# Neighbours' mean, last layernorm, nibble features, four pipelines and output joined in three chunks; pipeline results transposed, 32 columns wide

## The edit

The mean and the nibble unit become one block, `mean_and_nibbles`; `node_products` keeps the two products ahead of the mean. TensorE issues the ten blocks of the mean whole for blocks 0 to 6 and in two halves for 7 to 9, with the features and the first two units (chunk 0, pipelines 0 and 1) placed between them; the units of chunks 1 and 2 follow behind the mean. VectorE averages, normalizes and decodes by chunk. The sum of `x` and its normalized rows moves to GpSimd, by block. The features of both pipelines and positions stand in four strips of 32 columns, so that one transpose per block turns all of them. The third layer now holds 32 columns of W[2] as weights (RESULT to RESULT + 31) and streams the hidden values; its result is transposed, gets its bias on ScalarE and is turned back by TensorE. The stores follow by chunk. The diff is cut to its core:

```diff
--- before.py
+++ after.py
-def neighbour_mean(k):
+def node_products(k):
...
-        with ExitStack() as c3:
...
-def nibble_unit(k):
+ROW = 32
+def mean_and_nibbles(k):
...
+    UNITS = [(ci, pipe) for ci in range(NCH) for pipe in range(2)]
...
+        featT = k.sbuf("featuresT", [P, 2, BANK], F32, c)
+        w0 = k.sbuf("pipe_w0", [P, GE_DIM], F32, c)
+        yT = k.sbuf("pipe_yT", [P, 2, BANK], F32, c)
...
+                for b0, nb in COLS:
+                    of = slice(b0, b0 + nb)
+                    sp.wait_ge(x_summed, b0 + nb)
+                    sp.dma_start(rows(k.out)[:, of, 0:OUTPUT_LO], k.x[:, of, 0:OUTPUT_LO]).then_inc(stored, 16)
+                    sp.dma_start(rows(k.out)[:, of, OUTPUT_HI:D], k.x[:, of, OUTPUT_HI:D]).then_inc(stored, 16)
+                for n, of in enumerate((slice(0, COLS[0][1]), slice(COLS[0][1], NB))):
+                    sp.wait_ge(final, n + 1)
+                    sp.dma_start(rows(k.out)[:, of, OUTPUT_LO:OUTPUT_HI], k.x[:, of, OUTPUT_LO:OUTPUT_HI]
+                                 ).then_inc(stored, 16)
+                sp.wait_ge(stored, 16 * (2 * NCH + 2))
...
+                for b in range(NB):
+                    gp.wait_ge(xn_set, b + 1)
+                    gp.tensor_tensor(k.x[:, b, :], k.x[:, b, :], k.xn[:, b, :], ALU.add).then_inc(x_summed, 1)
...
+                def mean(b, d0, d1):
+                    if d0 == 0 and b >= 2:
+                        pe.wait_ge(meaned, b - 1)
+                    for d in range(d0, d1):
+                        last = pe.matmul(sum_ps[b % 2][0:NP, :], pairs[:, d, b * NP:(b + 1) * NP], beta[:, d, :],
+                                         start=(d == 0), stop=(d == NB - 1))
+                    if d1 == NB:
+                        last.then_inc(summed, 1)
+                def features(ci):
+                    b0, nb = COLS[ci]
+                    pe.wait_ge(feat_set, ci + 1)
+                    if ci:
+                        pe.wait_ge(feat_in, ci)
+                    else:
+                        pe.wait_ge(inv_set, 1)
+                    for i in range(nb):
+                        last = pe.transpose(tr_ps[:, i * NP:(i + 1) * NP],
+                                            feat[:, b0 + i].rearrange("p r n -> p (r n)"), k.ident[0:NP, 0:NP])
+                    last.then_inc(feat_turned, 1)
+                def first(u, m):
+                    ci, pipe = UNITS[u]
+                    pe.wait_ge(feat_in, ci + 1)
+                    for pos in range(2):
+                        n, r = 4 * u + 2 * m + pos, ROW * (2 * pipe + pos)
                         if n >= 2:
+                            pe.wait_ge(h1_in, n - 1)
+                        pe.matmul(l1_ps[pos][0:GH, 0:width(ci)], w0[r:r + 4, m * GH:(m + 1) * GH],
+                                  featT[r:r + 4, ci % 2, 0:width(ci)], start=True, stop=True).then_inc(firsts, 1)
+                def second(u, pos):
+                    ci, pipe = UNITS[u]
+                    pe.wait_ge(h1_in, 4 * u + 4)
                     for m in range(2):
+                        n = 4 * u + 2 * pos + m
+                        if n >= 2:
+                            pe.wait_ge(h2_in, n - 1)
                         for kk in range(2):
+                            last = pe.matmul(l2_ps[m][0:GH, 0:width(ci)], w1[:, pipe, kk, m * GH:(m + 1) * GH],
+                                             h1[:, u % 2, pos, kk, 0:width(ci)], start=(kk == 0), stop=(kk == 1))
+                        last.then_inc(seconds, 1)
+                def third(u):
+                    ci, pipe = UNITS[u]
+                    pe.wait_ge(h2_in, 4 * u + 4)
+                    if pipe == 0 and ci:
+                        pe.wait_ge(y_in, ci)
+                    for pos in range(2):
+                        r = ROW * (2 * pipe + pos)
                         for kk in range(2):
+                            last = pe.matmul(y_ps[r:r + ROW, 0:width(ci)], w2[:, pipe, kk, RESULT:RESULT + ROW],
+                                             h2[:, u % 2, pos, kk, 0:width(ci)], start=(kk == 0), stop=(kk == 1))
+                    last.then_inc(thirds, 1)
+                def back(ci):
+                    pe.wait_ge(y_in, ci + 1)
+                    if ci < 2:
+                        pe.wait_ge(meaned, NB - 1 + ci)
+                    else:
+                        pe.wait_ge(picked, 1)
+                    for i in range(COLS[ci][1]):
+                        last = pe.transpose(sum_ps[ci % 2][0:NP, i * P:(i + 1) * P], yT[:, ci % 2, i * NP:(i + 1) * NP],
+                                            k.ident[:])
+                    last.then_inc(turned_back, 1)
+                pe.wait_ge(ones_set, 1)
+                for b in range(NB):
+                    last = pe.matmul(tr_ps[0:NP, 2 * b:2 * b + 2], edges_of[:, b * NP:(b + 1) * NP], ones[0:NP, :],
+                                     start=True, stop=True)
+                last.then_inc(counted, 1)
+                HALF = NB // 2
+                for b in range(6):
+                    mean(b, 0, NB)
+                features(0)
+                mean(6, 0, NB)
+                pe.wait_ge(w_loaded, LOADS)
+                first(0, 0)
+                mean(7, 0, HALF)
+                first(0, 1)
+                mean(7, HALF, NB)
+                second(0, 0)
+                second(0, 1)
+                first(1, 0)
+                mean(8, 0, HALF)
+                third(0)
+                first(1, 1)
+                mean(8, HALF, NB)
+                second(1, 0)
+                second(1, 1)
+                mean(9, 0, HALF)
+                third(1)
+                mean(9, HALF, NB)
+                features(1)
+                first(2, 0)
+                back(0)
+                first(2, 1)
+                for u in range(2, len(UNITS)):
+                    more = u + 1 < len(UNITS)
+                    if u == 3:
+                        features(2)
+                    second(u, 0)
+                    if more:
+                        first(u + 1, 0)
+                    if u == 4:
+                        back(1)
+                    second(u, 1)
+                    if more:
+                        first(u + 1, 1)
+                    third(u)
+                back(2)
...
+                def results(ci):
+                    act.wait_ge(thirds, 2 * ci + 2)
+                    act.activation(yT[:, ci % 2, 0:width(ci)], y_ps[:, 0:width(ci)], ACT.Identity, bias=b2[:]
+                                   ).then_inc(y_in, 1)
+                root(0)
+                features_in(0)
+                act.wait_ge(w_loaded, LOADS)
+                hidden1(0, 0)
+                hidden1(0, 1)
+                hidden1(1, 0)
+                root(1)
+                hidden1(1, 1)
+                results(0)
+                features_in(1)
+                hidden1(2, 0)
+                hidden1(2, 1)
+                root(2)
+                hidden1(3, 0)
+                hidden1(3, 1)
+                features_in(2)
+                hidden1(4, 0)
+                hidden1(4, 1)
+                results(1)
+                hidden1(5, 0)
+                hidden1(5, 1)
+                results(2)
...
+                def averaged(b):
+                    vec.wait_ge(summed, b + 1)
+                    vec.scalar_tensor_tensor(k.x[:, b, :], sum_ps[b % 2][0:NP, :], inv[:, b:b + 1], k.x[:, b, :],
+                                             ALU.mult, ALU.add).then_inc(meaned, 1)
+                    vec.wait_ge(meaned, b + 1)
+                    ch.mark(vec.bn_stats(stats[:, b, :], k.x[:, b, :]))
+                def normed(ci):
+                    b0, nb = COLS[ci]
...
+                    for b in blocks:
+                        vec.tensor_scalar(k.xn[:, b, :], k.x[:, b, :], mv[:, b, 0:1], rstd[:, b:b + 1],
+                                          ALU.subtract, ALU.mult).then_inc(xn_set, 1)
...
+                def picks(ci):
+                    b0, nb = COLS[ci]
+                    vec.wait_ge(turned_back, ci + 1)
+                    view = sum_ps[ci % 2][0:NP, 0:nb * P].rearrange("p (b i o n) -> p b i o n", b=nb, i=2, o=2)
+                    for pipe, on_p in enumerate((add_on, sub_on)):
+                        ch.mark(vec.tensor_tensor(y[:, b0:b0 + nb, pipe], view[:, :, pipe, :, 0:2],
+                                                  on_p[:, b0:b0 + nb].unsqueeze(2).unsqueeze(3)
+                                                  .broadcast_to([NP, nb, 2, 2]), ALU.mult))
+                    ch.wait()
+                    vec.sem_inc(picked, 1)
+                def outputs(b0, b1):
...
+                vec.wait_ge(feat_cleared, 1)
+                for b in range(4):
+                    averaged(b)
+                normed(0)
+                for b in range(4, 8):
+                    averaged(b)
+                vec.wait_ge(w_loaded, LOADS)
+                hidden2(0, 0)
+                hidden2(0, 1)
+                normed(1)
```

(161 more changed lines are left out.)

117 lines of the change are left out of this document (31 added, 86 removed).

## The computation

```python
# x: (1250, 512)
alpha, beta = ln(x) @ wc, ln(x) @ wn
sums = segment_sum(beta[dst], src);  counts = segment_sum(1, src)
x = x + alpha + sums / counts[:, None] + bias

h = ln(x)
# four features per node and position pos = 0, 1: two decoded nibbles and two opcode columns of h
for W, b in ((Wa, ba), (Ws, bs)):            # two pipelines, two positions each
    y = relu(relu(f @ W[0] + b[0]) @ W[1] + b[1]) @ W[2] + b[2]    # 160 wide
m_add, m_sub = ...                            # from columns 0 to 2 of h
y = where(m_add, y_add, where(m_sub, y_sub, f))
out = x + h
out[:, 128:144] += 2 * one_hot(round(y[0, RESULT])) * active
out[:, 144:160] += 2 * one_hot(round(y[1, RESULT])) * active
out[:, 160] += carry(y[1, CARRY_OUT]) * active
```

## Where the time went without the edit

| | us |
|---|---|
| median of three runs | 3380.38 |
| the profiled execution's own time | 3379.42 |
| span of the profiled execution | 3377.7 |
| TensorE busy in the span | 2947.4 (87%) |
| VectorE busy in the span | 2101.9 (62%) |
| ScalarE busy in the span | 1848.4 (55%) |
| GpSimd busy in the span | 1389.0 (41%) |
| mean granted TensorE clock | 0.943 of full speed |

### Profiler output for the unedited kernel

How to read it: one execution, slowest core, us unless ns; L and a number is a source line. 1 busy time by engine, 2 the same in 40 slices (tenths; PEclk the granted TensorE clock), 3 DMA queues, 4 the chain that set the end, 5 groups by cost and what they waited for, 6 DMA issues and landing times. The chain is left out here.

```text
span 3377.7 us, 36033 instructions
## 1 busy us (share of the span) xinstructions
PE 2947.4 (87%) x8129; PEld 1273.4 (38%) x8129; DVE 2101.9 (62%) x3312; ACT 1848.4 (55%) x4924; POOL 1389.0 (41%) x1531
## 2 busy tenths in 40 slices
PE   3988887899998799998799999699999999969888
PEld 1322333333334333334333333344444544434334
DVE  7888864888884699885588887544555131251121
ACT  4666644899994799994799996322222211100010
POOL 5777740777770577772377774001111000020000
PEclk9999998999999999999899999898999889989955
DMA  6777751777771677772477775101000101000000
GB/s 202 210 211 210 211 144 35 242 207 207 210 210 34 206 210 210 210 207 77 160 210 205 210 210 172 44 0 28 16 16 16 64 13 37 25 28 0 5 27 4
DMA packets 153436, 417.44 MB, mean 124 GB/s; under 512 B 38038, under 2 KB 46689, under 8 KB 152934
## 3 DMA queue, kind: packets, MB, share of 16 engines
q0 software_dynamic: 109632, 358.78, 36.6%
q1 hardware_dynamic: 42265, 53.83, 5.1%
q10 hardware_dynamic: 1338, 2.62, 0.2%
HBM read 393.76 MB, written 16.75 MB: 122 GB/s over the span
## 5 line engine op out<-in xcount | busy, mean ns | idle before, releaser
L696 POOL DMA_INDIRECT gathered_rows<-node_table,src_i x1368 | 1295.4, 947 | 737.9 <-DMA node_table<-xe 308.1
L962 PE MATMUL sum_ps<-gathered_rows,one_hot_dst 128*128 128x512 f32 x2736 | 1335.8, 607 | 100.7 <-DVE gathered_rows L725 42.5
L725 DVE SCALAR_TENSOR_TENSOR gathered_rows<-we_ps,weight_neg,gathered_rows 128x512 f32<-128x512 f32 x1368 | 975.5, 746 | 171.2 <-DMA gathered_rows<-node_table,src_i 114.3
L962 PEld LDWEIGHTS sum_ps<-gathered_rows,one_hot_dst 128*128 128x128 f32 x2736 | 482.1, 190 | 614.6 <-issue 544.4
L885 ACT ACTIVATE dst_distance<-iota_dst,dst_neg 128x128 f32<-128x128 f32 x1368 | 528.0, 386 | 0.0
L870 ACT ACTIVATE hT<-iota_src_odd,pair_src_neg 128x1251 bf16<-128x1251 int16 x360 | 478.5, 1329 | 89.0 <-PE mm_ps L1070 88.4
L737 DVE TENSOR_TENSOR agg<-sum_ps,agg 125x512 f32 x684 | 468.2, 684 | 75.8 <-PEq L965 70.9
L893 ACT ACTIVATE one_hot_dst<-dst_distance 128x128 f32<-128x128 f32 x1368 | 406.2, 297 | 147.5 <-PE sum_ps L962 142.3
L1070 PE MATMUL mm_ps<-hT 128*128 128x417 bf16 x1080 | 250.6, 340 | 78.0 <-PE sum_ps L962 20.0
L1070 PEld LDWEIGHTS mm_ps<-hT 128*128 128x128 bf16 x1080 | 81.0, 96 | 397.4 <-issue 160.7
L1766 DVE SCALAR_TENSOR_TENSOR x_nodes<-out_ps,gate,x_nodes 125x512 f32<-125x512 f32 x80 | 60.1, 751 | 212.0 <-PE out_ps L1676 212.0
(11 more groups left out here) (308 smaller groups left out, 2547.6 us busy)
## 6 DMA issues: line engine op xcount, KB each, us to landing
gathered_rows<-node_table,src_i POOLq DMA_INDIRECT x1368, 3.7
node_table<-xe SPq DMA_DIRECT2D x40, 256.0 KB, 2.0
gine_w<-in_L_gnn_W SPq DMA_DIRECT2D x8, 1024.0 KB, 15.8
moe_w<-in_L_ffn_W SPq DMA_DIRECT2D x16, 512.0 KB, 4.4
pair_sums<-sums_of_pairs SPq DMA_DIRECT2D x1, 3127.5 KB, 10.8
pair_sums_in<-pair_sums SPq DMA_DIRECT2D x1, 3127.5 KB, 12.1
q_and_peak<-qT SPq DMA_DIRECT2D x8, 312.5 KB, 3.3
k_and_one<-kT SPq DMA_DIRECT2D x8, 312.5 KB, 4.4
```

What stands on the lines that cost most here:

```text
L696: gp.indirect_dma_start(out=rowsb[:, s, :], out_offset=None, in_=k.node_table[:, :], in_offset=bass.IndirectOffsetOnAxis(ap=k.src_i[:, t:t ...
L725: vec.scalar_tensor_tensor(rowsb[:, s, :], we_ps[:], k.weight_neg[:, t:t + 1], rowsb[:, s, :], ALU.mult, ALU.max).then_inc(mixed, 1)
L962: pe.matmul(sum_ps[g % BANKS][:], hot[:, s, :], rowsb[:, s, :], start=(j == 0), stop=(j == TG - 1)).then_inc(slot_free, 1)
```

## Expected

It took the pipelines, at half clock, to bound the end: from the mean's start at 3111, 3164 after six blocks, 3241 after chunk 0, 3329 after the rest, 3339 with the tail. It predicted 3337 us, range 3288 to 3352.

## Timing with the edit

New time over old: 0.9766, so faster.

The kernel takes 3301.95 us after the change (median of four runs, 3301.52 to 3302.73) against 3380.68 before: the ratio is 0.9766, with a 95% interval of 0.9752 to 0.9780. That is 78.7 us less.

The account below looks back on a forecast made before the run.

Parts of the forecast that it names:

- What bounds the end: Kernel's end before: the four pipelines, TensorE about 93% busy at a granted clock of 0.50, bound it at half speed.
- the gap of about 22 us: Normalization gap between the mean and the first pipeline matmul: about 22 us, said to leave the chain.
- One reading in it: Mean before the change: its hundred matmuls were read as taking 88.4 us at full clock.
- Four blocks of the mean and chunk 0's pipelines in 63 us at full clock: Mean's last four blocks with chunk 0's four items between: 35 + 28 = 63 us at full clock.
- 12 us more: Same stretch: clock drops in long pure pipeline stretches and returns in the mean's bursts, some 12 us more, to 3241.
- The 32-wide third layer saves nothing at half clock: Pipelines' third layer: two matmuls of 500 columns cost about 3.5 us, against 3.52 us for sixteen narrow records.
- an item (one pipeline, position and chunk) costs 13.9 us: Pipelines, 500 columns: three layers at 3.5 + 6.9 + 3.5 = 13.9 us at half clock, about 7 at full.
- The rest behind the mean in 88 us, at half clock: Other six items' worth after chunk 0: 83 us at half clock, less 3, plus 8 for transposes and waits, to 3329.
- The case of the full clock to the end: Pipelines entered without an idle gap keep full clock to the end: about 45 us less, 3290, chance 0.25.
- The slower case: Clock falls at the first pipeline matmul, the mean's bursts never lift it: 3394, timed 3397; slower given 0.03.
- The tail of 10.5 us: Kernel's end: the tail, 9.1 us before, becomes about 10.5 us with the results' way back.
- the forecast span of 3339 us: Whole kernel: the sum, from the mean's start at 3111 through 3241 and 3329 plus the tail, gives 3339 us.

## Afterwards

### Why the prediction was right, and which terms of its sum were not

**Why the kernel got faster.** The outcome is 78.7 us less, and three causes of nearly equal size account for most of it. The first is the end of the serial order: before, 22.5 us lay between the mean and the first pipeline product (3199.3 to 3221.8 us), in which TensorE mostly waited while VectorE normalized all ten blocks; now these steps lie under the mean. This share is read from the two traces. The second is the clock of the first chunk's pipelines: they run at 1.00 (3166 to 3223 us), behind products of the mean without a seam, that is, without a stretch of transposes, waits for ScalarE and first-layer products. With all of the mean issued ahead of chunk 0's second and third layers, and such a seam put between, the kernel took 22.9 us longer than with the same order and no seam (3325.45 against 3302.55 us). The third is the strips: with the first layer of both positions on one strip of rows the kernel took 12.5 us more (1.7 of them, in the profiled execution, by a fall of the clock), with the third layer of both on one strip of 32 columns 11.5 us more, 24.0 us together. These three are 69 us. Of what is left, most are the waits for the last eviction ahead of each of the twelve third layers, 8.9 us in all, of which one of 0.6 us remains. The groups by line of the kernel before have them:

```profile
L2018 PE MATMUL y_ps<-pipe_w,pipe_h 80*125 80x2 f32 x160 | 35.5, 351 | 8.9 <-DVE pipe_h L2078 8.9
```

The shares overlap: with both strips undone at once, and the mean ahead of the pipelines, the loss was 42 us: there the clock fell amid chunk 0 (0.61 from 3219 to 3222 us), behind first-layer products that took nearly twice as long (1.83 us a pair). Even so that kernel took 36.1 us less than the kernel before (3344.69 against 3380.77 us).

**What bounds the end, and that the gap of about 22 us leaves the chain:** right. TensorE is 20.00 of 20 us busy both from 3180 to 3200 and from 3200 to 3220 us. One reading in it was not: the mean did not run wholly at full clock, as its first 4 us in the kernel before (3111 to 3115 us) were at 0.50. That changed nothing, as the kernel after has such a dip too (0.53 from 3110 to 3114 us, 0.62 from 3114 to 3118).

**Four blocks of the mean and chunk 0's pipelines in 63 us at full clock, and 12 us more because the clock drops in the long stretches of pipeline work:** mis-sized by 19 us. They took 56.3 us (3167.0 to 3223.3): chunk 0's pipelines 21 instead of 28, for the strips, and nothing of the 12. The clock did not drop, and it had no need of the mean's bursts: with all of the mean issued first, the same pipelines ran 20 us by themselves at a clock of 1.00, and the time was the same, 3302.55 us.

**The 32-wide third layer saves nothing at half clock, and an item (one pipeline, position and chunk) costs 13.9 us:** this step failed. I priced each product alone, by times of the kernel before, in which no two products next to each other used different strips of rows or columns. An item cost about 10.6 us at half clock, half of a unit of two (13.8 for the second layer, 3.8 for the first, 3.5 for the third). The pairs on different strips overlap: 1.88 us for two first-layer products of 500 columns instead of 3.55, and 3.49 instead of 6.9 us for four third-layer ones. The diff showed the strips: `r = ROW * (2 * pipe + pos)` in both layers. The runs with both positions on one strip show what two are worth: a factor of 1.9 in the first layer (3.55 against 1.88 us for a pair at half clock) and of 1.9 in the third (6.88 against 3.56 us for a unit, in the timelines).

**The rest behind the mean in 88 us, at half clock:** 68.5 us were measured (3223.3 to 3291.8), 20 us less, for the strips. That the clock falls there was right, the reason was not. I took it that pipeline work by itself gets no more than half, because it had not in 140 us. Here it did not lift a clock that had fallen (0.50 from 3240 to 3292 us in the kernel after), but behind the mean without a seam it ran on at 1.00: with chunk 1's transposes put between the halves of the mean's last block, and its first layer among chunk 0's second-layer products, TensorE had no seam behind the mean, the clock stayed at 1.00 to the end of the pipelines, and the kernel took 3268.16 us, 33.8 less.

**The case of the full clock to the end, 3290 us at a chance of 0.25:** it did not come about. The time came near that case by the strips and by the clock that held on chunk 0, with the clock at half from 3226 us on. The slower case, in which the clock falls at the first pipeline product and the mean's bursts never lift it, did not come about either; where it did fall among these bursts, with the first layer on one strip of rows, it was at 1.00 again some 3 us later.

**The tail of 10.5 us:** 7.8 us, from the last third-layer product at 3291.8 us to the end of the span. It was 9.1 before.

In sum the forecast span of 3339 us was 39 us too long, from two terms of nearly the same size: the work around the mean and the work behind it. The forecast of 3337 us stands 2 us below that sum, with no reason given. The direction stood. That the range held the time was luck: its lower end came from another case, the full clock to the end, than the one that occurred.

### What to carry to other kernels

When a diff changes the start rows or columns of small matmul operands, price the products in pairs, not one by one: on two strips a pair of first-layer products took 1.88 us here, on one 3.55, and the rows of a kernel that used one strip do not show that. When a stage runs at half clock, look at what TensorE did just before the clock fell, and not only at the stage itself: pipeline work that stayed at 0.50 for 111 us behind a seam ran 45 us at 1.00 without one, so a short seam of transposes, waits and shallow products can cost a multiple of its own length: here the seam ahead of chunk 1 was 6.3 us long (3223.3 to 3229.6), and taking it away saved 33.8. A forecast that stands on "this work never got more than half" should ask whether it ever began at full, and behind what: in the kernel before it began at 1.00 (3222 to 3224 us) and lost it within some 3 us (0.70 from 3224 to 3226, 0.50 behind), in first-layer products that came from waits and transposes.

### What the runs showed of the hardware

In these runs the clock went with what had run before. Products 80 rows deep, with short first-layer products between them, ran 20 us at 1.00 when they followed the mean's products (3202 to 3222 us with the mean first), and 45 us in the kernel without a seam behind the mean (3215 to 3260 us). The same products, TensorE busy 106.83 of 111 us, stayed at 0.50 for the time that was left when a seam stood ahead of them (3204 to 3315 us). TensorE lost it while busy, too: with both strips undone and the mean first the clock fell (1.00 from 3214 to 3219 us, 0.61 from 3219 to 3222) with no wait of TensorE, behind first-layer products only four rows deep, and with the first layer alone on one strip it fell too, for some 3 us (0.59 from 3207 to 3210), until the mean's products ran at 1.00 again. It did not fall behind each such pair: four stood among the mean's products in that kernel, and only behind the last, which followed third-layer products, was it lost (1.00 from 3175 to 3207 us). With the first layer on two strips, and so about half as long (0.99 us a pair instead of 1.82), the clock held, whether the mean's last blocks stood among the pipelines (1.00 from 3180 to 3223 us) or ahead of them (1.00 from 3202 to 3222 us).

VectorE's comparisons on the normalized rows got slower as the sum of rows moved to GpSimd and ran beside them: 1238 ns for 125x256 elements, where 125x640 had taken 494 ns before. The groups by line of the kernel after:

```profile
L1956 POOL TENSOR_TENSOR x_nodes<-x_nodes,x_normed 125x512 f32<-125x512 f32 x10 | 13.9, 1413 | 117.3 <-DVE x_normed L2148 117.3
...
L2151 DVE TENSOR_SCALAR windows<-x_normed 125x256 f32<-125x256 f32 x2 | 2.5, 1238 | 0.1
```

VectorE is not what TensorE waits for there (from 3118 to 3226 us TensorE's only wait is one of 0.7 us for ScalarE), so this cost nothing here. Whether the addition beside them is what made them slower is not shown: the last chunk's comparison, 125x128 elements, took 1173 ns in the kernel after, and 213 ns in the kernel without a seam behind the mean, where it lay wholly within an addition of GpSimd that took 1.87 us. No run separated the cause.
